# One decoder layer in f32: fewer three-pass down products, a new order of calls, identity transpositions in early gaps

### Which function is being tuned?

```python
x = x + attn(layernorm(x))         # windows of 32 tokens, 16 heads of 8, causal, RMS-normed q and k
x = x + xattn(layernorm(x), ctx)   # 16 heads of 64 over 64 context tokens
x = x + ffn(layernorm(x))
def ffn(x):                        # 16 experts (128 x 128), top 4 of the two best of 4 groups, 2 shared
    h = einsum('td,edf->etf', x, gate_w); u = einsum('td,edf->etf', x, up_w)
    y = einsum('etf,efd->etd', silu(h) * u, down_w)
    return einsum('etd,te->td', y, combine) + silu(x @ sh_gate_w) * (x @ sh_up_w) @ sh_down_w
```

### What does the change do?

Three things are changed. `TRIPLE` starts at unit 11, so the down products of units 7 to 10 are one f32 matmul each, without `split_act_hi` and `split_act_lo`, and the products of the units 7 to 10 go to SBUF. The calls of all four compute engines are put in a new order, and with them the turns of the shared PSUM banks. And `keep_busy`, which transposes the identity into a PSUM bank and is unused otherwise, is called six more times (32 transpositions). There are no new functions.

```diff
-        TRIPLE = range(7, NK - 1)
+        TRIPLE = range(11, NK - 1)
...
-        WIDE_TURNS = [("scores", 0), ("A", 0), ("scores", 1), ("y", 0), ("A", 1), ("out", 0), ("scores", 2),
+        WIDE_TURNS = [("scores", 0), ("A", 0), ("scores", 1), ("A", 1), ("y", 0), ("out", 0), ("scores", 2),
...
@@ GpSimd: split_lo(8) to split_act_lo(11) @@
             split_lo(7)
-            split_down_lo(1)
             split_lo(8)
-            split_down_lo(2)
             split_lo(9)
+            split_down_lo(0)
             split_lo(10)
-            split_down_lo(3)
             split_lo(11)
+            split_x3(6)
             split_lo(12)
             split_lo(13)
             split_lo(14)
-            split_x3(6)
-            split_down_lo(4)
-            split_act_lo(7)
-            split_act_lo(8)
-            split_act_lo(9)
             split_lo(15)
-            split_act_lo(10)
+            split_down_lo(1)
+            split_x3(7)
+            split_down_lo(2)
+            split_down_lo(3)
             split_lo(16)
             split_act_lo(11)
...
@@ VectorE @@
             group_scores(1)
             multiply(5)
+            rank_groups(1)
             weigh(2)
             weigh(3)
             weigh(4)
+            weigh(5)
             multiply(6)
-            weigh(5)
+            multiply(7)
             weigh(6)
-            multiply(7)
             weigh(7)
             multiply(8)
             weigh(8)
+            mask_groups(1)
             multiply(9)
-            rank_groups(1)
+            multiply(10)
+            choose_experts(1)
             weigh(9)
...
@@ TensorE, start @@
             keep_busy(12)
             transpose_xn(0, 0, T1[:, 0:P])
+            keep_busy(2)
             project_v(0)
             fold(("ctx", 0))
             project_qkv(0)
+            keep_busy(9)
             fold(("wq", 0), halves=(0,))
             fold(("wq", 0), halves=(1,))
+            keep_busy(9)
+            transpose_qk(0)
             fold(("wq", 1))
-            transpose_qk(0)
+            keep_busy(6)
             transpose_xn(0, 1, T1[:, 0:P])
+            keep_busy(3)
             project_qkv(1)
             project_v(1)
             scores1(0)
             fold(("kv", 0), halves=(0,))
             fold(("kv", 0), halves=(1,))
+            keep_busy(3)
             transpose_qk(1)
             fold_A(0)
...
@@ TensorE, experts @@
+            up(5)
             gate(6)
-            up(5)
+            gate(7)
             up(6)
-            gate(7)
+            gate(8)
             up(7)
-            gate(8)
+            gate(9)
             down(2)
-            gate(9)
             down(3)
             down(4)
+            down(5)
             up(8)
-            down(5)
             gate(10)
             up(9)
             gate(11)
             down(6)
+            up(10)
             gate(12)
```

### What does the profiler show before the change?

One profiled execution on the slowest core, in us unless ns is written; L12 is line 12 of the kernel. 1 busy time (PEld: TensorE's weight loads), 2 busy tenths in 40 slices (PEclk: granted clock), 3 DMA queues, 4 the chain that ended last, 5 costly groups with the idle time before them and its releaser, 6 DMA issues.

```text
span 195.2 us, 4807 instructions
## 1 busy us (share of the span) xinstructions
PE 177.7 (91%) x1671; PEld 127.9 (66%) x1671; DVE 145.9 (75%) x296; ACT 116.2 (60%) x276; POOL 121.7 (62%) x190
## 2 busy tenths in 40 slices
PE   5579999999878999999999989997997999999984
PEld 5345666666545657877787757455765888888863
DVE  2636387868877888888899876999999566756841
ACT  2344778677776678866778677153624663663640
POOL 4726234625671866887978766983966665746670
PEclk9855799999999999999999999999999999999999
DMA  4667000000007029200000006462330066443301
GB/s 121 168 230 200 3 0 7 5 3 3 0 27 195 0 77 291 67 3 2 0 0 3 0 7 199 149 217 72 126 104 0 7 218 178 175 130 108 111 0 54
DMA packets 16983, 15.92 MB, mean 82 GB/s; under 512 B 1841, under 2 KB 12609, under 8 KB 16833
## 3 DMA queue, kind: packets, MB, share of 16 engines
q1 hardware_dynamic: 16672, 15.49, 26.3%
q10 hardware_dynamic: 288, 0.13, 0.2%
HBM read 15.03 MB, written 0.59 MB: 80 GB/s over the span
## 4 chain that ended last, share of the span: by engine, by line
PE 63%; DVE 14%; DMA 6%; issue 5%; ACT 5%; POOL 2%; SPq 2%; DVEq 0%; ACTq 0%; POOLq 0%
PE wide L1771 8%; PE bank L1799 6%; PE wide L1829 5%; PE wide L1830 5%; PE wide L1831 5%; PE bank L1716 4%; DMA wkv_sb<-w_rows 3%; PE bank L1870 3%; PE bank L1871 3%; PE bank L1873 3%; PE wide L1731 3%; DMA wq_sb<-in_L_xattn_w_q_dram 2%; PE bank L1625 2%; PE bank L1785 2%; DVE vbd L1398 2%
## 5 line engine op out<-in xcount | busy, mean ns | idle before, releaser
L627 POOL TENSOR_TENSOR aw_lo<-vbd,aw_hi 128x512 fp32r<-128x512 f32 x26 | 33.4, 1295 | 20.3 <-ACT aw_hi L902 20.1
L886 ACT ACTIVATE kbd<-wide 128x512 f32<-128x512 f32 x36 | 21.4, 598 | 27.2 <-DVE wide L1387 16.3
L1829 PE MATMUL wide<-x3hi,gu_lo 128*128 128x512 f32 x72 | 31.4, 436 | 2.2 <-DVE vbd L1398 1.5
L1830 PE MATMUL wide<-x3lo,gu_hi 128*128 128x512 f32 x72 | 28.6, 397 | 0.0
L1831 PE MATMUL wide<-x3hi,gu_hi 128*128 128x512 f32 x72 | 28.3, 393 | 0.0
L1387 DVE TENSOR_TENSOR wide<-kbd,wide 128x512 f32<-128x512 f32 x27 | 18.5, 689 | 10.6 <-PE wide L1831 7.4
L902 ACT CAST aw_hi<-vbd 128x512 fp32r<-128x512 f32 x26 | 15.8, 617 | 6.4 <-DVE vbd L1398 4.3
L1398 DVE TENSOR_TENSOR vbd<-wide,wkv_sb 128x512 f32<-128x512 f32 x27 | 18.5, 689 | 1.3 <-DMA wkv_sb<-w_rows 0.6
L1829 PEld LDWEIGHTS wide<-x3hi,gu_lo 128*128 128x128 f32 x72 | 13.5, 188 | 8.2 <-issue 3.6
L515 POOL TENSOR_TENSOR p<-p,rs 128x1024 f32<-128x1024 f32 x8 | 15.2, 1903 | 3.6 <-DVE rs L1239 3.6
L1799 PE MATMUL bank<-vo_fold,p2T 128*128 128x128 f32 x128 | 16.7, 280 | 0.5 <-DVE x L1245 0.4
(11 more groups left out here) (176 smaller groups left out, 416.2 us busy)
## 6 DMA issues: line engine op xcount, KB each, us to landing
wkv_sb<-w_rows SPq DMA_DIRECT2D x32, 256.0 KB, 3.2
wkv_sb<-in_L_xattn_w_kv_dram SPq DMA_DIRECT2D x1, 1024.0 KB, 4.8
kv<-in_L_ffn_gate_w_dram SPq DMA_DIRECT2D x4, 256.0 KB, 4.2
kv<-in_L_ffn_up_w_dram SPq DMA_DIRECT2D x4, 256.0 KB, 5.2
wq_sb<-in_L_xattn_w_q_dram SPq DMA_DIRECT2D x1, 512.0 KB, 4.6
wout_sb<-in_L_xattn_w_out_dram SPq DMA_DIRECT2D x1, 512.0 KB, 6.5
wq_sb<-in_L_ffn_down_w_dram SPq DMA_DIRECT2D x1, 512.0 KB, 3.8
wqT<-in_L_ffn_down_w_dram SPq DMA_DIRECT2D x1, 512.0 KB, 5.1
```

The source lines that it names most:

```text
L627: pool.tensor_tensor(aw_lo[:, k % 3, :], weighted_of(k), aw_hi[:, k % 3, :].bitcast(F32), ALU.subtract).then_inc(alo_s, 1)
L886: sc.activation(sil[:, k % 2, :], bank[up_bank(k)], ACT.Silu).then_inc(sil_s, 1)
L1829: pe.matmul(dst, lo, x3hi[:, cols], start=True, stop=False)
L1830: pe.matmul(dst, hi, x3lo[:, cols], start=False, stop=False)
```

### What were the times without the change?

| | |
|---|---|
| median of 3 runs | 195.54 us (192.97, 195.54, 196.81) |
| the profiled execution | 196.71 us, span 195.2 us |
| TensorE busy | 177.7 us, 91% |
| VectorE busy | 145.9 us, 75% |
| GpSimd busy | 121.7 us, 62% |
| ScalarE busy | 116.2 us, 60% |
| mean granted TensorE clock | 0.965 |

### What happened to the run time?

The edit saved 2.9% of the run time.

The changed kernel took 189.41 us (median of 4, 189.37 to 189.79) against 195.5 us; the ratio is 0.971, 95% interval 0.967 to 0.975. The profiled execution took 189.37 us.

What follows compares the result with a forecast made beforehand. TensorE, busy 91% of the span, was taken to bound the kernel. With the clock held, 195.5 - 3.5 - 1.5 - 0.5 = 190.0 us; it took 190.5 us, 8 in 10 between 187.0 and 194.8.

Steps and rivals of the forecast that it cites:

- The clock holds and gives 3.5 us: Start, 8 to 22 us: added transpositions in TensorE's gaps keep the clock full, gaining 3.5 us, with a chance of about 65%.
- the weights' loads: Start: the clock falls in a 1.65 us query-weight wait; the key/value-weight wait takes part of the 5.7 us.
- Four f32 products give back 1 us of TensorE: Expert units 7 to 10: f32 product 0.43 to 0.5 us, three passes 0.70 us; about 1 us of TensorE saved.
- The experts gain 1.5 us net: Expert part: f32 products, freed GpSimd time and earlier group ranking, against slower SBUF weighings, gain 1.5 us net.
- an earlier ranking of the expert groups: Expert part, VectorE: an earlier group ranking fills its DMA wait; no separate size, counted in the 1.5 us net.
- SBUF weighings cost VectorE more: Experts, on a nearly full VectorE: a weighing takes 0.95 to 1.38 us from SBUF, 0.69 us from PSUM.
- 0.5 us from the order elsewhere: Outside the start and experts terms: the new order of calls gains 0.5 us more.

### Why was the prediction right in its total and wrong in several of its steps?

The time was forecast at 190.5 us (187.0 to 194.8) and was 189.41. The main cause of the 6.1 us is the new order of calls. With the transpositions and the f32 products but the old order the kernel took 195.68 us, no less than before; with the new order and the f32 products, without the 32 transpositions, it took 191.40 us. Within the order two places carry most: VectorE's routing of the second half of the tokens (put back alone: 194.76 us, +5.4) and ScalarE's tanh of the cross-attention gate (put back alone: 191.53 us, +2.1, from three executions between 190.51 and 192.30). These are undone one at a time and need not add up.

1. "The clock holds and gives 3.5 us." The clock did hold at 1.00 (2.4 GHz) from 8 to 22 us, where it had been at or near 0.50. But the transpositions are worth 2.0 us on the new order and nothing on the old one (194.88 us, against 195.22 beside it). The step that failed is that the start would follow TensorE's clock: it has a fixed point, the load of the gate row (0.5 KB), which lands at 16 us. In the old order the tanh that needs this row stood ahead of the scaling of tile 1's queries and keys on ScalarE. With the clock held, its wait grew from 0.93 to 2.68 us, TensorE waited 1.88 us for tile 1, and the clock fell there after all, to 0.71 on average from 16 to 20 us. The forecast named the weights' loads and not this one. With the tanh behind tile 3 the old order with the transpositions gained (193.72 us). In the Trainium skill, "TensorE: Matmul & The Clock Gate", "Architectural detail: the array is 16× 32×32, not 1× 128×128", states that ScalarE and VectorE take their queues in strict order. The traces agree: GpSimd had tile 1's scale factors ready at 14.4 us, and the scaling started at 16.16 us, behind the tanh.

2. "Four f32 products give back 1 us of TensorE." The sign was wrong. Two f32 matmuls of 256 columns in 0.43 us were read as two products; they are the two recorded halves of one, and 512 columns take 0.86 us. Three fp32r passes take 0.70 us, so the four units cost 0.6 us by this price. That change alone made the expert part 0.6 us longer (96.4 against 95.8 us), and on top of the transpositions 0.1 us. In the Trainium skill, "FP8 and Floating Point Precision", "TensorE Precision Notes", gives true FP32 four passes; the trace shows two matmuls, and 0.86 us is 3.7 times a pass of 0.233 us.

3. "The experts gain 1.5 us net." They gained 3.2 us (95.8 to 92.6 us in the profiles), although their products grew by 0.6 us. The idea was an earlier ranking of the expert groups in VectorE's wait for the first weight rows. It paid, but not by filling the wait alone: moved there in the old order it made the kernel slower (196.78 us). What counts is what GpSimd does meanwhile. The new order also delays ScalarE's roundings of the weights, so GpSimd waits 4.79 us for them, and in that hole the four comparisons take 0.22 us each; beside GpSimd's subtractions they take 0.51 to 1.19 us. In the Trainium skill, "SBUF — State Buffer", "SBUF: two separate sides", says that a VectorE operation with two SBUF inputs and a GpSimd operation that reads SBUF lock each other out for a whole instruction. The traces agree: a comparison of 0.22 us took up to 1.31 us before, about one GpSimd operation (1.29 us), while a weighing (the product with the routing weights) with one input in PSUM kept its 0.69 us.

4. "SBUF weighings cost VectorE more." They did, 0.96 to 1.04 us on average between 108 and 140 us, against 0.69 us. TensorE had products to fill the time and no longer waited for VectorE.

5. "0.5 us from the order elsewhere." The tanh's place, counted nowhere, is worth about 2.1 us, part of it through the clock, which fell again with the tanh put back (0.64 and 0.51 from 18 to 22 us).

That the total came out is in part luck: the missed gain of the order stood against two terms that were too high, the clock's 3.5 us (2.0 measured) and the f32 products' 1 us (which cost 0.6).

Of the routing's 5.4 us, some 1.7 us is by estimate the clock: with the routing put back TensorE waited 1.75 and 2.15 us for VectorE, and the granted clock then fell to 0.50 from 144 to 146 us. Open stays how the experts' 3.2 us divide among VectorE's, ScalarE's, GpSimd's and TensorE's lists. The routing's place is necessary, and not sufficient: the kernel with the 32 transpositions, the late tanh and the early routing, all else old, took 194.61 us. Whether the new order needs the GpSimd time that the f32 products free is open too: it was not run with three-pass products for units 7 to 10.

### What carries over to other kernels?

- Before paying filler work to hold TensorE's clock, look for the next fixed point: a load that lands at a set time (here 15.9 to 16.1 us in four traces) with an engine's queue behind it. A one-element activation that waits for a small load belongs behind the work that doesn't need it.
- Small two-input VectorE operations on SBUF are put where GpSimd is idle, and it can pay to make GpSimd idle there. An idle slot on VectorE is worth little if GpSimd works through it.
- Price an operation by the start of the next one on its engine, and check how many instructions the trace has for one call.

### What did the runs show of the hardware that was not expected?

- VectorE lost 7.2 us of busy time (145.9 to 138.7) with the same 296 instructions; read with the durations above, part of its busy time is waiting for GpSimd. Leaving out the GpSimd work of the four units, in the old order, brought it to 142.6 us; putting the routing back in the changed kernel brought it to 141.6 us. A tensor_tensor_scan took 1.15 us before and 0.28 us after. The reduction that ends the ranking, with one input, took 0.22 us in both.
- With only the 32 transpositions added, the executions with a mean granted clock of 0.99 took 195.9 to 197.3 us and those at 1.00 took 194.5 to 195.0 us: a short fall of the clock goes with 1 to 2 us. With the late tanh and the early routing besides, they took 194.6 to 195.0 us at 0.99 and 193.2 to 193.3 us at 1.00, and the traced one of these held 1.00 through a wait of 2.32 us. The same kernel falls in some executions and not in others.
- In the old order two traces with the same calls at the start were at half clock from 8 to 22 us and from about 9 to 16 us, and the attention part ended at 95.7 and at 93.3 us.
- One trace without a clock record shows a mean of 1.00 while four transpositions take 1.09 us at 8.3 us, as they did at 0.50; with the clock held they take 0.63 us. The duration of a known matmul is the better witness.
